# GpSimd's order in the FFN steps of a macaron block: the newer round's product ahead of the older round's FP4 scaling

### What is the reference?

```
def fp4_quant_dequant(x):            # blocks of 16 along the last dim
    scale = max(max|xb| / 6, 1e-12)
    idx = searchsorted(MID, |xb / scale|)
    return GRID[idx] * sign(xb) * scale       # GRID 0 .5 1 1.5 2 3 4 6

def ffn(x):                          # widths 128 -> 352 -> 128
    gate = fp4(x) @ fp4(w_gate).T
    up   = fp4(x) @ fp4(w_up).T
    h    = silu(gate) * up
    return fp4(h) @ fp4(w_down).T

x = x + 0.5 * ffn(layernorm(x))
x = x + attention(layernorm(x))      # five projections, a complex scan over the tokens, an output projection
x = x + 0.5 * ffn(layernorm(x))
```

### What was edited?

GpSimd's step d now does V(d) first, then F(d-1), then attn_norm_scale(d-4). And the mean and variance of each pair (pair_mean_var, pair_sq) get a place of their own, eight in all, where two were used in turn.

```diff
-        pair_mean_var = sb("pair_mean_var", [P, 2, 2, 2])
-        pair_sq = sb("pair_sq", [P, 2, 2])
+        pair_mean_var = sb("pair_mean_var", [P, PAIRS, 2, 2])
+        pair_sq = sb("pair_sq", [P, PAIRS, 2])
...
             def attn_norm_scale(i):
-                at, slot = slice(2 * i, 2 * i + 2), i % 2
+                at = slice(2 * i, 2 * i + 2)
                 pool.wait_ge(pair_varied, 2 * i + 2)
-                nc.gpsimd.tensor_scalar(pair_sq[:, slot, :], pair_mean_var[:, slot, :, 1], D + EPS, EPS * EPS,
+                nc.gpsimd.tensor_scalar(pair_sq[:, i, :], pair_mean_var[:, i, :, 1], D + EPS, EPS * EPS,
                                         ALU.mult, ALU.add).then_inc(norm_squared, 1)
-                nc.gpsimd.tensor_copy(mean[:, at], pair_mean_var[:, slot, :, 0]).then_inc(norm_ready, 1)
+                nc.gpsimd.tensor_copy(mean[:, at], pair_mean_var[:, i, :, 0]).then_inc(norm_ready, 1)
                 pool.wait_ge(norm_squared, CHUNKS + i + 1)
-                nc.gpsimd.tensor_tensor(norm_scale[:, at], pair_sq[:, slot, :], minus_half[:, 0:2], ALU.pow
+                nc.gpsimd.tensor_tensor(norm_scale[:, at], pair_sq[:, i, :], minus_half[:, 0:2], ALU.pow
                                         ).then_inc(norm_ready, 1)
...
             def ffn_step(f, d):
 
+                if d < PAIRS:
+                    value(round_of(f, d), q_slot(f, d), *cols_of(d))
                 if 1 <= d <= PAIRS:
                     fp4(round_of(f, d - 1), q_slot(f, d - 1), *cols_of(d - 1))
                 if f == 0 and 4 <= d:
                     attn_norm_scale(d - 4)
-                if d < PAIRS:
-                    value(round_of(f, d), q_slot(f, d), *cols_of(d))
...
-                    nc.vector.bn_aggr(pair_mean_var[:, i % 2, t, :], stats[:, t, :]).then_inc(pair_varied, 1)
+                    nc.vector.bn_aggr(pair_mean_var[:, i, t, :], stats[:, t, :]).then_inc(pair_varied, 1)
```

### What did one profiled run look like?

One profiled execution on the slowest core, in us unless ns is written; L12 is line 12 of the kernel. 1 busy time (PEld: TensorE's weight loads), 2 busy tenths in 40 slices (PEclk: granted clock), 3 DMA queues, 4 the chain that ended last, 5 costly groups with the idle time before them and its releaser, 6 DMA issues.

```text
span 250.9 us, 2236 instructions
## 1 busy us (share of the span) xinstructions
PE 133.8 (53%) x601; PEld 97.9 (39%) x601; DVE 185.8 (74%) x386; ACT 101.8 (41%) x188; POOL 105.8 (42%) x134
## 2 busy tenths in 40 slices
PE   0056463666778469999100000331928866678654
PEld 0023132454566458888000000221604445456544
DVE  3867728799879964755629999999657889988630
ACT  2423333543133224465899852020433254433220
POOL 2508503555655553645300125265136444455520
PEclk9999675999979858999755555555865799999775
DMA  7500000000000000000000000000000000000010
GB/s 203 124 0 1 0 0 0 0 0 4 1 0 0 1 3 0 0 0 0 0 0 0 0 0 0 0 5 0 0 0 0 0 3 21 21 21 22 21 44 21
DMA packets 6220, 3.24 MB, mean 13 GB/s; under 512 B 512, under 2 KB 6208, under 8 KB 6208
## 3 DMA queue, kind: packets, MB, share of 16 engines
q1 hardware_dynamic: 5680, 2.74, 4.1%
q10 hardware_dynamic: 528, 0.36, 0.5%
HBM read 2.05 MB, written 1.05 MB: 12 GB/s over the span
## 4 chain that ended last, share of the span: by engine, by line
POOL 28%; DVE 23%; issue 23%; PE 16%; ACT 7%; DMA 1%; POOLq 1%; DVEq 0%
POOL q_val L687 11%; POOL q_fp L694 11%; PE psum L388 9%; POOL norm_scale L678 3%; PE psum L353 3%; DVE q_round L808 2%; DVE stats L799 2%; DVE tangent L1008 2%; DVE q_round L811 2%; ACT psum L509 2%; DMA x_tok<-in_L_attn_x_dram 1%; DVE recip L1033 1%; PE psum L317 1%; DVE psum L998 1%; DVE psum L1011 1%
## 5 line engine op out<-in xcount | busy, mean ns | idle before, releaser
L694 POOL TENSOR_TENSOR q_fp<-q_round,q_nscale 128x960 f32<-128x960 f32 (+3 forms) x21 | 30.1, 1432 | 55.7 <-DVE q_round L811 55.7
L509 ACT ACTIVATE psum<-q_val 128x960 int32<-128x960 f32 (+1 forms) x16 | 13.9, 867 | 58.0 <-POOL q_val L687 58.0
L687 POOL TENSOR_TENSOR q_val<-q_in,q_inv 128x960 f32<-128x960 f32 (+3 forms) x21 | 30.9, 1471 | 11.1 <-DVE q_inv L826 11.1
L353 PE MATMUL psum<-down_T,xh_T 128*128 128x128 f32 (+1 forms) x192 | 29.1, 310 | 9.6 <-ACT xh_T L521 9.6
L353 PEld LDWEIGHTS psum<-down_T,xh_T 128*128 128x128 f32 (+1 forms) x192 | 27.9, 221 | 13.8 <-ACT xh_T L521 11.7
L808 DVE SCALAR_TENSOR_TENSOR q_round<-psum,q_val 128x960 f32<-128x960 int32 (+3 forms) x21 | 19.2, 916 | 15.6 <-ACT psum L509 7.8
L397 PE MATMUL psum<-wo_sb,kv 128*128 128x128 f32 x32 | 7.1, 393 | 43.6 <-DVE kv L1046 43.6
L333 PE MATMUL psum<-gate_T,pre_T 128*128 128x352 f32 x32 | 18.0, 655 | 17.9 <-ACT silu L527 16.0
L805 DVE TENSOR_REDUCE q_amax<-q_in 128x60 f32<-128x960 f32 (+3 forms) x21 | 19.1, 910 | 8.3 <-ACT q_in L491 7.8
L397 PEld LDWEIGHTS psum<-wo_sb,kv 128*128 128x128 f32 x32 | 6.4, 295 | 44.5 <-issue 39.5
L388 PE MATMUL psum<-a_T,proj_w 128*128 128x256 f32 x96 | 22.5, 385 | 0.0
(11 more groups left out here) (106 smaller groups left out, 288.7 us busy)
## 6 DMA issues: line engine op xcount, KB each, us to landing
x_tok<-in_L_attn_x_dram SPq DMA_DIRECT2D x4, 256.0 KB, 4.3
out_dram<-x_tok SPq DMA_DIRECT2D x8, 128.0 KB, 1.8
w_raw<-in_L_ffn_w_down_dram ACTq DMA_DIRECT2D x1, 176.0 KB, 3.7
w_raw<-in_L_ffn_w_gate_dram ACTq DMA_DIRECT2D x1, 128.0 KB, 3.4
w_raw<-in_L_ffn_w_up_dram SPq DMA_DIRECT2D x1, 128.0 KB, 3.5
proj_raw<-in_L_attn_wa_dram SPq DMA_DIRECT2D x1, 128.0 KB, 3.2
proj_raw<-in_L_attn_wq_dram SPq DMA_DIRECT2D x1, 64.0 KB, 4.2
proj_raw<-in_L_attn_wk_dram SPq DMA_DIRECT2D x1, 64.0 KB, 4.0
```

The lines of the kernel that those rows point to most:

```text
L353: mm = nc.tensor.matmul(psum[:, DN, t * D:(t + 1) * D], xh_T[0:n, s % 2, t, c, :], down_T[0:n, c, :], start=(c == 0), stop=(c == NCH - 1))
L509: nc.scalar.activation(sq_ps[:, lo:hi], q_val[:, q_slot(f, s), lo:hi], ACT.Square, scale=FOURTH_SCALE).then_inc(q_squared, 1)
L687: nc.gpsimd.tensor_tensor(blocks(q_val[:, slot, lo:hi]), blocks(q_in[:, slot, lo:hi]), spread(q_inv[:, slot, lo // BLOCK:hi // BLOCK], n), ...
L694: nc.gpsimd.tensor_tensor(blocks(q_fp4[:, slot, lo:hi]), blocks(q_round[:, slot, lo:hi]), spread(q_nscale[:, slot, lo // BLOCK:hi // BLOCK ...
```

### What were the times without the change?

| | |
|---|---|
| time, median of three runs | 252.39 us (252.16 to 252.75) |
| the profiled execution: its time, its span | 252.65 us, 250.9 us |
| mean granted TensorE clock | 0.786 of 2.4 GHz |
| TensorE matmuls, weight loads | 133.8 us (53%), 97.9 us (39%) |
| VectorE | 185.8 us (74%) |
| ScalarE | 101.8 us (41%) |
| GpSimd | 105.8 us (42%) |
| chain that ended last, by engine | GpSimd 28%, VectorE 23%, issue 23%, TensorE 16%, ScalarE 7% |

### What happened to the run time?

Faster: a run takes 8.8% less time than it did.

| | before | after |
|---|---|---|
| median (lowest to highest) | 252.57 us (252.16 to 253.79), 4 runs | 229.93 us (229.5 to 232.43), 4 runs |
| ratio after to before, 95% interval | | 0.9117 [0.9043, 0.9191] |
| profiled execution: time, span | 252.65, 250.9 us | 229.50, 227.7 us |
| mean granted TensorE clock | 0.786 | 0.825 |
| VectorE busy | 185.8 us (74%) | 174.7 us (77%) |

22.6 us are gone between the medians, 23.15 between the two profiled executions. The ratios here leave out executions that lay over 1.5% above the fastest of their kernel; the medians and ranges hold them.

The account below looks back on a forecast made before the run. It took a closed loop of 7.07 us per step, set by GpSimd's order, as the bound. Savings of 10.4 (phase 0) and 9.6 us (phase 1) took 252.65 to 232.65, less 0.26 for the median: 232.4 us, range 229 to 238.

Parts of the forecast that it names:

- the tails: Work behind F(7) in each phase: by TensorE's clock, gains left are 7.5 to 11.8 us (phase 1), 9.6 to 11.2 (phase 0).
- the steps: H(2) to F(7) in each phase, summed step by step: 10.5 us less in phase 0, 10.2 less in phase 1.
- The closed loop: GpSimd's order ties V, square, Ra, Rs and F into a 7.07 us cycle; V first opens it.
- VectorE's queue: VectorE's own instructions in a step: 5.50 us at 960 columns, 6.02 with phase 0's stats, 4.59 at 704 columns.
- the way over TensorE: Rs(d-2) through F, transposes, gate and up to H(d+1): 6.35 us, giving a 5.19 step where VectorE's queue is shorter.
- V beside leave, Ra and Rs: GpSimd's V running beside these VectorE instructions, not seen in the trace at this width; taken to cost nothing.
- Rival 3: V holds Ra and Rs: steps lose 0.3 to 0.6 us, ends win about 2 per phase; about 252 us, 4%.
- the sum 20.0: Total us saved over both phases, tails included: 10.4 in phase 0 plus 9.6 in phase 1.
- half-clock end: TensorE at 1.2 GHz behind F(7): 2.7 us of phase 1's gain lost, 0.9 of phase 0's.
- rival 1: TensorE at half clock behind both phases: only 9.6 + 7.5 = 17.1 us less, so 235.3 us; 18%.
- Rival 2: The wait moves to S1 on F(d-2): five steps in both phases lose 0.5 us each; 237.4 us, 11%.
- Rival 4: TensorE's clock falls to half within the steps, lengthening its path to 8.1 us per 960 step; 263 us, 3%.

Follow-up runs that it names:

- second set: The changed kernel itself, unaltered, measured once more beside later kernels: 232.07 us, ratio 0.9182 to the kernel before.
- places_only: Against the kernel before: eight places for the pairs' mean and variance, GpSimd's old order kept; 252.25 us, ratio 0.9999.
- two_places_wait: Against the changed kernel: two places used in turn instead of eight, with a VectorE wait until the norm has read them; 230.18 us.
- the four kernels with more work: A GpSimd sum added in phase 1 to the kernel before (256.24 us) and the changed one (232.34), or four VectorE statistics likewise (251.91 and 234.0).
- pool_more_new: Against the changed kernel: one more GpSimd sum of 256 columns at the end of steps 1 to 7 of phase 1; 232.34 us.
- busy_both: Against the changed kernel: filler transposes on idle TensorE ahead of phase 1 and between phase 0's two gate matmuls of pair 2; 229.18 us.
- phase1_only: Against the changed kernel: the new GpSimd order in phase 1 only, phase 0 in the old order; 241.41 us.
- busy_phase1: Against the changed kernel: filler transposes on idle TensorE after phase 1's first gate matmuls of pair 1; 230.8 us.
- after_again: The changed kernel itself, unaltered, run once more: 232.07 us, its profiled execution 231.86.

### Why was the prediction right?

The forecast was 232.4 us, with 229 to 238 around it; 229.93 came, and 232.07 in the second set. That the second lies so near is in part luck: in its profiled execution the tails cost 1.0 more than the sum had, and the steps and the start gave 1.9 more.

*The closed loop, and that the order alone opens it:* shown. V starts 0.07 or 0.08 after R's end in every step, the order alone gives the whole gain (places_only, two_places_wait), and the four kernels with more work show which engine's work counted before and after. VectorE has no gap from H(3) to F(6) in phase 0, as forecast; in phase 1 it has three (0.29, 0.30 and 0.63).

*The steps.* Phase 1, H(2) to F(7): the terms 5.14, 5.50, 5.19, 5.19, 4.59, 7.1 came as 4.99, 5.30, 5.18, 5.37, 4.41, 7.26, in sum 32.5 for 32.7. Phase 0: 5.14, 6.02, 5.65, 5.11, 5.11, 9.16 came as 4.98, 5.91, 5.53, 5.00, 4.99, 8.93, in sum 35.3 for 36.2. Two terms of VectorE's queue were too long by about 0.08 each in every step: leave to Ra is 195.28 - 195.01 = 0.27 where I took leave's whole length of 0.36, and Rs to H is 197.54 - 196.46 = 1.08 where I took 1.16. So the next instruction can start before the recorded end of the one ahead, and a queue's sum has to go by differences of starts. Step 4 of phase 1 came at 5.18 for 5.19 by luck: I had it by the way over TensorE, but H(5) followed Rs without a wait, and the queue's 4.89 was lengthened by S1's 0.29 for F. By my own terms S1 of round 4 was due at 1.16 + 1.84 = 3.00 after Rs, ahead of F's end at 3.05; I had reckoned its slack for 960 columns only. The step that came longer, 5.37, is where H(6) waited for TensorE:

```profile
208.09 0.89 DVE L853 TENSOR_TENSOR q_in<-silu,psum 128x704 f32<-128x704 f32 x1 [0.63 <-PE psum L342]
```

There the way over TensorE decided, as the prediction had it for a shorter queue, but with 1.80 from the up matmuls to H where 1.46 was taken. Why is open: in two_places_wait the same stretch took 1.45 and the step 5.01.

*V beside leave, Ra and Rs:* free, the value I took. Ra at 195.28 took 1.14 under a V from 195.17, against 1.17 alone, and V took 1.83. Rival 3 falls. S1 is held to the end of a GpSimd instruction, 201.11 beside 201.07 in pool_more_new. That an instruction reads SBUF only isn't enough for it: A reads SBUF only, as S1 does, and took 1.15 at 193.15 under an F that ran from 192.40 to 194.22, and 1.15 at 188.18 with GpSimd idle. The Trainium skill (SBUF — State Buffer, "SBUF: two separate sides") has only VectorE instructions in a two-port mode, or with two SBUF inputs against a GpSimd read, shut out. Ra, with one input in PSUM and one in SBUF, agrees with that; in which mode A and S1 ran no run here shows.

*The tails were the step of mis-sized terms.* I took the middle between half and full clock for what is left of the gain, 9.6 and 10.4. The two executions of this kernel sit near the ends: the tail of phase 1 is 5.30 or 7.85, that of phase 0 2.63 or 3.92, against 6.83 and 3.28 before. Kernels with the same code there have values between: 6.64 (busy_both) and 6.72 (phase1_only) in phase 1, 3.24 (busy_phase1) and 3.48 (pool_more_new) in phase 0. In the timeline of phase1_only the last two groups of down matmuls show how: the clock fell within pair 6's (2.42; the granted clock is 0.50 from 233 to 236) and was back for pair 7's (1.60).

```profile
232.09 2.42 PE L353 MATMUL psum<-down_T,xh_T 128*128 128x128 f32 x12 [0.89 <-ACT xh_T L521]
...
236.68 1.60 PE L353 MATMUL psum<-down_T,xh_T 128*128 128x128 f32 x12 [0.89 <-ACT xh_T L521]
```

In the first profiled execution of the change both tails were short: they add 1.53 + 0.65 = 2.18 where the sum 20.0 had -0.7 for both (20.0 less the 20.7 of the steps). Of the 3.15 by which that execution undershot the 232.65 worked out for it, the tails are 2.9 and the steps 1.0, with 0.7 the other way in the start and the attention. In after_again both were long: -1.02 and -0.64. At the half-clock end I had reckoned -2.7 for phase 1; it is only -1.02, since there pair 6's transposes still ran at full clock and the fall came within its down matmuls (2.22, between 1.60 and 2.93). So rival 1 is half true: it comes in some executions, at less than its price.

*Rival 2* is there in traces: S1 waited 0.29 and 0.30 for F in two steps of phase 1, not 0.5 in every step. *Rival 4* fell: the clock row shows 9 through the steps of phase 1 and up to the last of phase 0.

The start of phase 0 wasn't in the sum, and moves by itself: H(2) at 44.02 to 45.64 in executions of one kernel, more than the tail of phase 0 does (2.63 and 3.92).

### What carries over to other kernels?

Where an engine of 42% stands high in the chain, look in its order for an instruction that waits for a late value and stands ahead of one whose inputs are long there. Reckon the new step as the longest of the cycles that are left, from start to start, each by its own rows. And where what follows hangs on TensorE's clock, take its two levels as the ends of a range, since the clock can fall and rise within the stretch, and measure whether a filler on an idle TensorE gives the better end: here it took another 2 to 3% off the changed kernel's time, though where it gained has no trace.

### What did the hardware show that was not expected?

The tail of the same program took 5.30 us in one execution and 7.85 in another, with a granted clock of 1.00 and 0.60 there. And instructions of four elements can cost as much as a large one, by who comes first. At the start of the kernel, VectorE's scaling of a weight (both inputs in SBUF) and GpSimd's product of four columns meet. The timeline of both engines in after:

```profile
7.11 0.96 DVE L898 TENSOR_TENSOR w_raw<-w_raw,w_inv 128x768 f32<-128x768 f32 x1
7.31 0.82 POOL L681 TENSOR_TENSOR norm_shift<-norm_shift,norm_scale 128x4 f32<-128x4 f32 x1
```

And in after_again:

```profile
7.14 0.20 POOL L681 TENSOR_TENSOR norm_shift<-norm_shift,norm_scale 128x4 f32<-128x4 f32 x1
7.17 0.98 DVE L898 TENSOR_TENSOR w_raw<-w_raw,w_inv 128x768 f32<-128x768 f32 x1
```

0.82 or 0.20, by 0.17 us of earlier start. This and a first load of 3.54 against 3.38 are part of why H(2) of phase 0 differs between executions; how much of it was not measured.
